# Reciprocal deviation of the layer norms as exp of minus half the logarithm on ScalarE, in place of a power on GpSimd

## The chip, the cores and the metric

The kernel runs on one core of a Trainium2 chip. The metric is the device time of one execution, in microseconds. A core has five engines with their own instruction streams: TensorE (PE), VectorE (DVE), ScalarE (ACT), GpSimd (POOL) and SyncE (SP). They meet at semaphores, and each takes its instructions in the order in which they were written.

## The reference

Four layers of a graph network run over 3,327 nodes with 256 features each (padded to 26 tiles of 128 nodes). Layers 0, 2 and 3 of the reference (called transformer layers 0, 1 and 2 in the kernel) are attention over the neighbours with 8 heads and a feed-forward part:

```python
def layer_norm(x, gamma, beta, eps=1e-05):
    mu = jnp.mean(x, axis=-1, keepdims=True)
    var = jnp.var(x, axis=-1, keepdims=True)
    return (x - mu) * jax.lax.rsqrt(var + eps) * gamma + beta
qkv = layer_norm(x, g1, be1) @ w_qkv
scores = jnp.where(mask, scores, -jnp.inf)
attn = jax.nn.softmax(scores, axis=-1)
x = x + out @ w_proj + b_proj
h2 = layer_norm(x, g2, be2)
x = x + jax.nn.gelu(h2 @ w1 + b1) @ w2 + b2
```

Layer 1 of the reference is a graph-attention layer: rows are averaged over their neighbours with weights, projected, added to x, and normalised by a layer norm again. The whole has seven layer norms over all nodes.

## The kernel before

The kernel has five stages. Nodes are handled in tiles of 128 (one node to a partition) and mostly in pairs of tiles, of which there are 13. A layer norm of a pair has four steps, and the change touches the third:

- VectorE takes the statistics (`statistics`: L229 twice, then L236 and L237), which gives a mean and a variance for each node.
- VectorE's semaphore `variance_0` or `variance_1` tells that they are there. There are two sets of buffers, one for the norm inside a layer (0), one for the norm ahead of the next layer's query, key and value (1).
- `reciprocal_deviation` on GpSimd adds epsilon (L263) and raises to the power of minus one half (L265), on 128 partitions by 2 numbers, and tells `rstd_0` or `rstd_1`.
- VectorE normalises (L254, L255), TensorE turns the result (L281) and ScalarE evicts it, with the norm's scale and bias (L286, L287).

The first stage reads the adjacency matrix, one tile of rows at a time. ScalarE makes bfloat16 rows of it (L476), GpSimd numbers the edges (L680), VectorE finds each node's neighbours (L511 to L547), TensorE turns the rows and ScalarE stores them. Beside it the first norm, query, key and value are computed, a pair of tiles every two steps. ScalarE's and GpSimd's orders follow the loop over tiles.

A transformer layer gathers rows of neighbours by GpSimd's indirect DMAs (L1325, L1330) into a ring of 22 buffers. VectorE multiplies and sums (L1178, L1184), ScalarE takes the Exp (L1126), VectorE weighs the values (L1216, L1225), TensorE adds them up (L1050). The work of the pairs (projection, norm, two feed-forward products with Gelu on ScalarE at L1147, residual) is spread over these steps by a list of ticks, ten to a pair, the same for all engines: norm at tick 2, "deviation" at 3, "normalise" at 5, "turn" at 6, the up-products at 7 and 9. In transformer layer 1 the next layer's norm follows at ticks 16 to 19 ("qkv_deviation" at 17, which is tick 7 of the next pair, ahead of that pair's first up-product).

The graph-attention stage goes in turns of four steps for each pair. In each turn TensorE multiplies the turned adjacency (L1440), turns the mean of the neighbours (L1452) into the bank `ps_t`, from which ScalarE evicts it (L1503), projects it (L1460), turns normalised rows into the same bank (L281), and computes query, key and value of an earlier pair (L305), which ScalarE evicts (L326 and L327 for query and key, L330 for value). "gat_deviation" and "qkv_deviation", of two different pairs, stand in the same step of a turn, behind a "v0" and ahead of a "qk1", "turn_mean" and "mean0":

```python
stages = (..., (2, "turn_mean"), (3, "gat_project"), (4, "gat_norm"), (5, "gat_deviation"), (6, "gat_normalise"), ...,
          (9, "qkv_deviation"), (10, "qkv_normalise"), (11, "qkv_turn"), (12, "qk0"), (13, "v0"), (14, "qk1"), (15, "v1"))
plan = schedule("gat", [(4 * (g + 1) + o, stage, g) for g in range(PAIRS) for o, stage in stages])
```

ScalarE evaluates a curve (Exp, Gelu) from a table. A table load (ACT_TABLE_LOAD) is put into the program wherever the loaded table doesn't have the function that comes next; it is not written in the kernel.

Of the kernel before, what the change touches and what calls it, by code (L numbers as in the profile page):

```python
# [17 lines left out]
P = 128  # L18
# [71 lines left out]
def graph_layers(nc, x_d, adj_d, layers_d, gat_d, out_d, n_real):  # L90
# [31 lines left out]
    with ExitStack() as top:  # L122
# [39 lines left out]
        minus_half = sbuf("minus_half", [P, 2])  # L162
# [14 lines left out]
        for name in (  # L177
                "vector_steps", "pool_steps",
# [14 lines left out]
        vec, psteps = Steps(S["vector_steps"]), Steps(S["pool_steps"])  # L193
# [65 lines left out]
        def reciprocal_deviation(pool, of):  # L259

            k_norm = rstd_n[of].one_more()
            pool.wait_ge(S[f"variance_{of}"], k_norm)
            pool.tensor_scalar(nw_2[:, of, 0, :], mv_2[:, of, :, 1], EPS, None, ALU.add).then_inc(psteps.sem, psteps.one())  # L263
            pool.wait_ge(psteps.sem, psteps.n)
            pool.tensor_tensor(nw_2[:, of, 0, :], nw_2[:, of, 0, :], minus_half[:], ALU.pow).then_inc(S[f"rstd_{of}"], 1)  # L265
# [96 lines left out]
        with ExitStack() as ph:  # L362
# [102 lines left out]
            def first_act(act):  # L465
# [14 lines left out]
                for t in range(T + 4):  # L480
# [16 lines left out]
                    for stage, g in plan.get(t, []):  # L497
                        if stage not in ("qkv_norm", "qkv_normalise"):
                            qkv_act(act, "first", 0, stage, g)
                act.wait_ge(S["scattered"], 16 * T)  # L500
# [141 lines left out]
            def first_pool(pool):  # L642
# [14 lines left out]
                pool.memset(minus_half[:], -0.5).then_inc(S["constants"], 1)  # L657
# [17 lines left out]
                for t in range(T):  # L675
                    b = t % 2
                    pool.wait_ge(S["rows_bf"], t + 1)
                    if t >= 2:
                        pool.wait_ge(S["searched"], t - 1)
                    pool.tensor_tensor(found[b].rearrange("p (s c) -> p s c", c=SEGMENT), adj_b_2[b].rearrange("p (s c) -> p s c", c=SEGMENT),  # L680
                                       iota_s[:].unsqueeze(1).to_broadcast([P, SEGS, SEGMENT]), ALU.mult).then_inc(S["numbered"], 1)
                    if t % 2 == 1:
                        reciprocal_deviation(pool, 1)
# [219 lines left out]
        def transformer_layer(L, table, next_table):  # L903
# [6 lines left out]
            with ExitStack() as ph:  # L910
# [211 lines left out]
                def layer_act(act):  # L1122
# [5 lines left out]
                    def feed_forward(stage, g):  # L1128
# [20 lines left out]
                        elif stage == "gat_turn":  # L1149
                            act.wait_ge(S["t_full"], uses.no("t", phase, stage, g))  # L1150
                            if g > 0:
                                act.wait_ge(S["o0_full"], uses.no("o0", phase, "gat_tile1", g - 1))
                            act.activation(h1T[:].rearrange("p k n -> p (k n)"), ps_t[:], ACT.Copy).then_inc(S["t_free"], 1)
                        elif stage in ("qkv_turn", "qk0", "qk1", "v0", "v1"):
                            qkv_act(act, phase, 2, stage, g)
# [160 lines left out]
                def layer_pool(pool):  # L1316
# [16 lines left out]
                    def feed_forward(stage, g):  # L1333
# [3 lines left out]
                        if stage == "deviation":  # L1337
                            reciprocal_deviation(pool, 0)
                        elif stage == "qkv_deviation":
                            reciprocal_deviation(pool, 1)  # L1340
                        elif stage == "scatter":
# [38 lines left out]
        def gat_layer(next_table):  # L1380
            with ExitStack() as ph:
# [99 lines left out]
                def gat_act(act):  # L1481
# [10 lines left out]
                    def rest(stage, g):  # L1492
# [6 lines left out]
                        elif stage == "turn_mean":  # L1499
# [3 lines left out]
                            act.activation(nbT[:], ps_t[0:GH, 0:2 * P], ACT.Copy).then_inc(S["t_free"], 1)  # L1503
                        elif stage in ("qkv_turn", "qk0", "qk1", "v0", "v1"):
                            qkv_act(act, "gat", 1, stage, g)
# [111 lines left out]
                def gat_pool(pool):  # L1617
# [3 lines left out]
                    for u in range(4 * PAIRS + 16):  # L1621
                        for stage, g in plan.get(u, []):
# [6 lines left out]
                            elif stage == "gat_deviation":  # L1629
                                reciprocal_deviation(pool, 0)  # L1630
                            elif stage == "qkv_deviation":
                                reciprocal_deviation(pool, 1)
# [61 lines left out]
```

## Time and profile before

| | |
|---|---|
| three timed runs | 2149.68, 2154.69, 2160.43 us (median 2154.69) |
| the profiled execution's own time | 2155.97 us |
| its span, from first to last instruction | 2154.2 us |
| TensorE matmuls busy | 1498.6 us (70%) |
| VectorE busy | 1548.9 us (72%) |
| ScalarE busy | 686.1 us (32%) |
| GpSimd busy | 1173.1 us (54%) |
| stages: adjacency and first norm, layer 0, graph attention, layer 1, layer 2 | they begin at about 0, 430, 940, 1130 and 1665 us |

Busy time is the sum of an engine's instructions; waiting isn't in it. The granted clock of TensorE is given as a share of full speed: 0.50 is 1.2 GHz and 1.00 is 2.4 GHz, and a mean over a stretch lies between.

### The profile page before, as it was taken

How to read it: one execution, taken by the hardware profiler on the slowest of the kernel's cores; microseconds unless marked ns; L12 is line 12 of the kernel's file. 1: busy time of each engine (PE TensorE's matmuls, PEld its weight loads, DVE VectorE, ACT ScalarE, POOL GpSimd, SP SyncE). 2: the span in 40 equal slices, each digit the busy share in tenths (PEclk: the TensorE clock that was granted, in tenths of full speed). 3: DMA queues.
4: the chain of work that ended last, by engine and by line, in shares of the span. 5: the costliest groups of instructions: out<-in, count | busy, mean ns of one | idle time of the engine just before them, and what ended most of it. 6: DMA issues, size and time to landing. Idle time of an engine off the chain costs nothing. (4 is left out here: it accounts for less than half of the span.)

```text
span 2154.2 us, 23350 instructions
## 1 busy us (share of the span) xinstructions
PE 1498.6 (70%) x7150; PEld 1106.1 (51%) x7150; DVE 1548.9 (72%) x3743; ACT 686.1 (32%) x1211; POOL 1173.1 (54%) x1196
## 2 busy tenths in 40 slices
PE   3665555117987888739981788888887178878886
PEld 2433333005765666637750566666665046656665
DVE  6999999148778887326644878888751388889881
ACT  5655553002432333212330243244332023223321
POOL 7544552475777666003437566767621737667640
PEclk9766666557888999969995799899999579989988
DMA  9555541184666555044438566756621736576530
GB/s 332 202 195 198 198 166 56 33 289 130 192 182 192 178 173 169 9 133 137 169 126 282 150 191 198 208 186 207 202 67 73 265 124 190 171 196 186 179 112 10
DMA packets 126566, 358.56 MB, mean 166 GB/s; under 512 B 29076, under 2 KB 46744, under 8 KB 123096
## 3 DMA queue, kind: packets, MB, share of 16 engines
q0 software_dynamic: 68336, 223.81, 34.3%
q1 hardware_dynamic: 52872, 129.48, 17.0%
q10 hardware_dynamic: 5216, 3.58, 0.6%
q8 instruction: 64, 1.05, 0.2%
q14 instruction: 78, 0.64, 0.1%
HBM read 293.40 MB, written 63.39 MB: 166 GB/s over the span
## 5 line engine op out<-in xcount | busy, mean ns | idle before, releaser
L1330 POOL DMA_INDIRECT gathered_edges<-node_rows,neighbour_rows x693 | 701.0, 1012 | 214.3 <-issue 199.2
L1050 PE MATMUL ps_a<-gathered_edges,identity_f 128*128 128x256 f32 x882 | 323.3, 482 | 364.2 <-DVE gathered_edges L1216 268.5
L1050 PEld LDWEIGHTS ps_a<-gathered_edges,identity_f 128*128 128x128 f32 x882 | 178.5, 229 | 461.8 <-DVE gathered_edges L1216 285.4
L1084 PE MATMUL ps_w<-ff_input_transposed,w_and_w 128*128 128x256 f32 x1248 | 308.2, 404 | 8.1 <-ACT ff_input_transposed L287 8.1
L1096 PE MATMUL ps_o<-w_and_w,ff_hidden 128*128 128x256 f32 x1248 | 292.9, 387 | 0.0
L305 PE MATMUL ps_o<-w_qkv,qkv_input_transposed 128*128 128x512 f32 (+1 forms) x624 | 274.9, 585 | 21.5 <-issue 20.2
L1084 PEld LDWEIGHTS ps_w<-ff_input_transposed,w_and_w 128*128 128x128 f32 x1248 | 255.5, 207 | 50.2 <-ACT ff_input_transposed L287 10.9
L1178 DVE TENSOR_TENSOR query_times_key<-gathered_edges 128x512 f32<-128x512 f32 (+1 forms) x441 | 270.1, 616 | 15.2 <-DMA gathered_edges<-node_rows,neighbour_rows 7.2
L1184 DVE TENSOR_REDUCE edge_scores<-query_times_key 128x16 f32<-128x512 f32 (+1 forms) x441 | 268.3, 610 | 2.5
L1216 DVE TENSOR_TENSOR gathered_edges<-gathered_edges,ps_q 128x512 f32<-128x512 f32 (+1 forms) x441 | 267.5, 607 | 2.9 <-ACT ps_q L1126 2.0
L1096 PEld LDWEIGHTS ps_o<-w_and_w,ff_hidden 128*128 128x128 f32 x1248 | 237.3, 193 | 40.4 <-issue 9.0
L680 POOL TENSOR_TENSOR w_and_w<-adj_rows_bf,column_in_segment 128x3328 bf16<-128x3328 bf16 x26 | 168.6, 6487 | 108.7 <-DVE edge_candidates L511 97.1
L263 POOL TENSOR_SCALAR reciprocal_deviation<-mean_and_variance 128x2 f32<-128x2 f32 x91 | 25.7, 283 | 346.7 <-DVE mean_and_variance L237 346.1
L305 PEld LDWEIGHTS ps_o<-w_qkv,qkv_input_transposed 128*128 128x128 f32 x624 | 134.9, 229 | 106.4 <-issue 96.4
L1147 ACT ACTIVATE ff_hidden<-ps_w,bias_and_norm_columns 128x256 f32<-128x256 f32 x312 | 127.8, 471 | 154.0 <-PE ps_w L1084 153.5
L1126 ACT ACTIVATE ps_q<-exponents 128x72 f32<-128x72 f32 (+4 forms) x78 | 18.7, 240 | 490.9 <-DVE exponents L1205 490.7
L1225 DVE TENSOR_TENSOR gathered_edges<-gathered_edges 128x256 f32<-128x256 f32 x330 | 139.6, 423 | 9.3
L522 DVE TENSOR_TENSOR edge_candidates<-edge_candidates 128x104 f32<-128x104 f32 x26 | 136.2, 5239 | 0.9
L448 PE MATMUL ps_w<-identity_bf,adj_rows_bf 128*128 128x128 bf16 x676 | 63.2, 255 | 95.7 <-ACT x_plus_bias L495 48.9
L511 DVE MAX8 edge_candidates<-w_and_w 128x8 f32<-128x256 bf16 x338 | 115.7, 409 | 17.6 <-POOL w_and_w L680 17.6
L281 PE MATMUL ps_t<-identity_f,normalised 128*128 128x128 f32 x312 | 65.1, 347 | 62.0 <-DVE normalised L255 61.5
L448 PEld LDWEIGHTS ps_w<-identity_bf,adj_rows_bf 128*128 128x128 bf16 x676 | 48.2, 114 | 104.9 <-ACT x_plus_bias L495 53.0
(171 smaller groups left out, 1933.0 us busy)
## 6 DMA issues: line engine op xcount, KB each, us to landing
adj_rows<-adj_in SPq DMA_DIRECT2D x26, 1664.0 KB, 7.4
node_rows<-kvq_to_store SPq DMA_DIRECT2D x52, 384.0 KB, 2.5
gathered_edges<-node_rows,neighbour_rows POOLq DMA_INDIRECT x693, 3.8
adj_transposed_in<-adj_transposed SPq DMA_DIRECT2D x26, 416.0 KB, 3.2
own_rows_by_place<-kvq_to_store SPq DMA_DIRECT2D x26, 384.0 KB, 3.1
gathered_edges<-own_rows_by_place SPq DMA_DIRECT2D x26, 384.0 KB, 4.4
node_rows<-x_nodes SPq DMA_DIRECT2D x52, 128.0 KB, 2.6
w_and_w<-L_w SPq DMA_DIRECT2D x6, 1024.0 KB, 13.4
```

The lines of the kernel that those rows point to most:

```text
L305: m = pe.matmul(ps_o[:, c0 // 512, 0:c1 - c0], h1T[:, k, i * P:(i + 1) * P], w_qkv[:, k, c0:c1], start=(k == 0), stop=(k == KD - 1))
L522: dve.tensor_tensor(cand[:, 0, :], cand[:, 0, :], cand[:, 1, :], ALU.add).then_inc(vec.sem, vec.one())
L680: pool.tensor_tensor(found[b].rearrange("p (s c) -> p s c", c=SEGMENT), adj_b_2[b].rearrange("p (s c) -> p s c", c=SEGMENT), iota_s[:].uns ...
L1050: pe.matmul(ps_a[:, 0:D], identf[:], ring[:, k % RING, 0, D:2 * D], start=(j == 0), stop=(j == duos[t] - 1)).then_inc(S["spread"], 1)
L1084: m = pe.matmul(ps_w[:, c % 2, j * 2 * P:(j + 1) * 2 * P], w_1[:, k, f * P:(f + 1) * P], h2T[:, k, :], start=(k == 0), stop=(k == KD - 1))
L1096: m = pe.matmul(ps_o[:, 1, i * D:(i + 1) * D], ffh[:, f, i * P:(i + 1) * P], w_2[:, f, :], start=False, stop=(i == 1 and f == KF - 1))
L1147: a = act.activation(ffh[:, f, :], src, ACT.Gelu_apprx_tanh, bias=cols[:, cb1 + f:cb1 + f + 1])
L1178: dve.tensor_tensor(prod[:, k % 2, 0:n, :], ring[:, k % RING, 0:n, 0:D], q, ALU.mult).then_inc(S["product"], 1)
L1184: dve.tensor_reduce(score[:, t % 2, first_slot(j) * HEADS:(first_slot(j) + n) * HEADS], prod[:, k % 2, 0:n, :].rearrange("p i (h c) -> p ( ...
L1216: last = dve.tensor_tensor(v, v, w.unsqueeze(3).to_broadcast([P, n, HEADS, HD]), ALU.mult)
L1225: last = dve.tensor_tensor(of[:, 0, :], of[:, 0, :], of[:, 1, :], ALU.add)
L1330: pool.indirect_dma_start(ring[:, k % RING, i, :], None, halves_d[table], bass.IndirectOffsetOnAxis(ap=nbr_row[:, t, c:c + 1], axis=0)).th ...
```

## The change

The addition and the power on GpSimd are replaced by two ScalarE activations, Ln with epsilon as its bias, then Exp with scale minus one half. The calls move from GpSimd's order to ScalarE's, into the same steps of the same plan. In the first stage the call stands at the end of every second step of ScalarE's loop.

```diff
-        def reciprocal_deviation(pool, of):
+        def reciprocal_deviation(act, of):
             k_norm = rstd_n[of].one_more()
-            pool.wait_ge(S[f"variance_{of}"], k_norm)
-            pool.tensor_scalar(nw_2[:, of, 0, :], mv_2[:, of, :, 1], EPS, None, ALU.add).then_inc(psteps.sem, psteps.one())
-            pool.wait_ge(psteps.sem, psteps.n)
-            pool.tensor_tensor(nw_2[:, of, 0, :], nw_2[:, of, 0, :], minus_half[:], ALU.pow).then_inc(S[f"rstd_{of}"], 1)
+            act.wait_ge(S[f"variance_{of}"], k_norm)
+            act.activation(nw_2[:, of, 0, :], mv_2[:, of, :, 1], ACT.Ln, bias=eps_col[:]).then_inc(logs.sem, logs.one())
+            act.wait_ge(logs.sem, logs.n)
+            act.activation(nw_2[:, of, 0, :], nw_2[:, of, 0, :], ACT.Exp, scale=-0.5).then_inc(S[f"rstd_{of}"], 1)
@@ first stage, ScalarE's loop over tiles
+                    if t < T and t % 2 == 1:
+                        if t == 1:
+                            act.wait_ge(S["constants"], N_CONST)
+                        reciprocal_deviation(act, 1)
@@ first stage, GpSimd
-                pool.memset(minus_half[:], -0.5).then_inc(S["constants"], 1)
+                pool.memset(eps_col[:], EPS).then_inc(S["constants"], 1)
-                    if t % 2 == 1:
-                        reciprocal_deviation(pool, 1)
@@ transformer layer, ScalarE (and out of GpSimd's order)
+                        elif stage == "deviation":
+                            reciprocal_deviation(act, 0)
+                        elif stage == "qkv_deviation":
+                            reciprocal_deviation(act, 1)
@@ graph attention, ScalarE (and out of GpSimd's order)
+                        elif stage == "gat_deviation":
+                            reciprocal_deviation(act, 0)
+                        elif stage == "qkv_deviation":
+                            reciprocal_deviation(act, 1)
```

## Rows read from the trace of the kernel before

**Rows 1.** Busy by stretch: stretch, us, busy of PE, PEld, DVE, ACT, POOL, clock, DMA, GB/s
```profile
975.00:1130.00 155.00, 145.04 (x912) 103.19 (x909) 93.46 (x330) 50.15 (x139) 65.57 (x90) 0.97 0.41 144
...
988.70:995.40 6.70, 6.70 (x21) 4.00 (x21) 4.28 (x7) 0.99 (x2) 2.97 (x3) 0.50 0.20 66
```

**Rows 2.** Groups by line, GpSimd: busy us, mean ns, idle before
```profile
L263 POOL TENSOR_SCALAR reciprocal_deviation<-mean_and_variance 128x2 f32<-128x2 f32 x91 | 25.7, 283 | 346.7 <-DVE mean_and_variance L237 346.1
...
L265 POOL TENSOR_TENSOR reciprocal_deviation<-reciprocal_deviation,minus_half 128x2 f32<-128x2 f32 x91 | 67.8, 745 | 7.6
```

**Rows 3.** Groups by line, VectorE's products
```profile
L1178 DVE TENSOR_TENSOR query_times_key<-gathered_edges 128x512 f32<-128x512 f32 (+1 forms) x441 | 270.1, 616 | 15.2 <-DMA gathered_edges<-node_rows,neighbour_rows 7.2 <-DMA gathered_edges<-own_rows_by_place 2.4 <-DMA gathered_edges<-node_r
```

**Rows 4.** Groups by line, ScalarE's table loads in the layers
```profile
L1147 ACT ACT_TABLE_LOAD x63 | 80.8, 1283 | 1.1
...
L1126 ACT ACT_TABLE_LOAD x61 | 78.3, 1283 | 9.1 <-PEq L1366 8.0
```

**Rows 5.** Timeline of ScalarE, layer 2: start us, us, what, idle before
```profile
1985.61 1.28 ACT L1126 ACT_TABLE_LOAD   x1
...
1986.90 0.22 ACT L1126 ACTIVATE ps_q<-exponents 128x56 f32<-128x56 f32 x1
...
1992.37 1.28 ACT L1126 ACT_TABLE_LOAD   x1
...
2001.15 0.25 ACT L1126 ACTIVATE ps_q<-exponents 128x96 f32<-128x96 f32 x1 [7.50 <-DVE exponents L1205]
```

**Rows 6.** Timeline of all engines, one turn of graph attention
```profile
1043.93 0.38 ACT L330 ACTIVATE kvq_to_store<-ps_o 128x256 f32<-128x256 f32 x1 [1.12 <-PE ps_o L305]
...
1044.15 0.22 POOL L263 TENSOR_SCALAR reciprocal_deviation<-mean_and_variance 128x2 f32<-128x2 f32 x1 [5.28 <-DVE mean_and_variance L237]
...
1046.78 0.38 ACT L326 ACTIVATE kvq_to_store<-ps_o 128x256 f32<-128x256 f32 x1 [2.47 <-PE ps_o L305]
...
1048.11 0.38 ACT L1503 ACTIVATE neighbour_transposed<-ps_t 64x256 f32<-64x256 f32 x1 [0.67 <-PE ps_t L1452]
...
1048.78 0.60 PE L281 MATMUL ps_t<-identity_f,normalised 128*128 128x128 f32 x4
...
1049.31 1.13 PE L1460 MATMUL ps_w<-gat_wp,neighbour_transposed 64*128 64x256 f32 x4
...
1050.37 1.28 PE L1440 MATMUL ps_q<-h_parts_and_one,adj_transposed_in 128*128 128x193 bf16 x13
...
1051.49 1.91 PE L305 MATMUL ps_o<-w_qkv,qkv_input_transposed 128*128 128x512 f32 x4
...
1055.43 0.38 ACT L330 ACTIVATE kvq_to_store<-ps_o 128x256 f32<-128x256 f32 x1 [1.12 <-PE ps_o L305]
```

**Rows 7.** Timeline of TensorE, an earlier turn
```profile
986.97 0.41 PE L1452 MATMUL ps_t<-identity_f,neighbour_mean 128*64 128x128 f32 x2 [1.63 <-DVE neighbour_mean L1576]
...
988.50 1.95 PE L1460 MATMUL ps_w<-gat_wp,neighbour_transposed 64*128 64x256 f32 x4
...
990.38 2.29 PE L1440 MATMUL ps_q<-h_parts_and_one,adj_transposed_in 128*128 128x193 bf16 x13
...
992.46 3.41 PE L305 MATMUL ps_o<-w_qkv,qkv_input_transposed 128*128 128x512 f32 x4
```

**Rows 8.** Timeline of ScalarE, first stage
```profile
126.61 0.56 ACT L286 ACTIVATE qkv_input_transposed<-ps_t,bias_and_norm_columns 128x256 f32<-128x256 f32 x1 [5.64 <-PE ps_t L281]
```

**Rows 9.** Timeline of VectorE, layer 2
```profile
1997.79 0.15 DVE L237 BATCH_NORM_AGGREGATE mean_and_variance<-norm_statistics 128x2 f32<-128x6 f32 x1
...
2003.17 0.41 DVE L254 TENSOR_SCALAR normalised<-x_nodes,mean_and_variance,reciprocal_deviation 128x256 f32<-128x256 f32 x1
```

**Rows 10.** Timeline, end of layer 1
```profile
1628.80 0.56 ACT L287 ACTIVATE ff_input_transposed<-ps_t,bias_and_norm_columns 128x256 f32<-128x256 f32 x1
...
1631.44 0.84 ACT L1147 ACTIVATE ff_hidden<-ps_w,bias_and_norm_columns 128x256 f32<-128x256 f32 x2 [2.08 <-PE ps_w L1084]
...
1655.14 0.41 DVE L254 TENSOR_SCALAR normalised<-x_nodes,mean_and_variance,reciprocal_deviation 128x256 f32<-128x256 f32 x1 [1.15 <-POOL reciprocal_deviation L265]
```

More of the change, by code:

```diff
@@ L161, in graph_layers @@
         nw_2 = sbuf("reciprocal_deviation", [P, 2, 1, 2])
-        minus_half = sbuf("minus_half", [P, 2])
+        eps_col = sbuf("epsilon", [P, 1])
         psum = lambda n, shape: top.enter_context(nc.psum_tensor(n, shape, F32))
@@ L177, in graph_layers @@
         for name in (
-                "vector_steps", "pool_steps",
+                "vector_steps", "logarithm",
                 "w_main", "w_qkv", "w_gat", "x_landed_0", "x_landed_1", "adj_landed_0", "adj_landed_1",
@@ L192, in graph_layers @@
         s_ring = [top.enter_context(nc.semaphore(f"edges_landed_{i}")) for i in range(RING)]
-        vec, psteps = Steps(S["vector_steps"]), Steps(S["pool_steps"])
+        vec, logs = Steps(S["vector_steps"]), Steps(S["logarithm"])
         uses = Uses()
@@ L1336, in feed_forward @@
                         row = lambda j: rows[:, j, :].unsqueeze(1).to_broadcast([P, 2, D])
[L1337 to L1341, printed above, removed]
+                        if stage == "scatter":
                             for i in range(2):
@@ L1628, in gat_pool @@
                                 pool.tensor_tensor(xb[:, 0], xp, row(0), ALU.add).then_inc(S["xbp"], 1)
[L1629 to L1632, printed above, removed]
                             elif stage == "gat_scale":
```

## The prediction

> **What bounds the kernel now.** I read the engine totals first: no engine is full over the span (VectorE 72%, TensorE 70%), so each stage has to be read alone. Then the table of stretches [rows 1]: in the turns of the graph-attention stage TensorE works 145 of 155 us, at a granted clock of 0.97, so what holds TensorE there lengthens the kernel one for one. Then the groups of the operations that leave: 91 additions of 283 ns and 91 powers of 745 ns on GpSimd, before which GpSimd stood 346.7 us for the variance [rows 2]. That looks like much and is not: what could be late because GpSimd stood is a gather, and VectorE waited 15.2 us in all for gathered rows before its products [rows 3]. Last, the groups of ScalarE's table loads: 63 before Gelu, 61 before Exp, 1.283 us each [rows 4]. ScalarE is busy 32% of the span; this says nothing, since the new pairs stand in its order, and only their place in a turn decides.
>
> **What one new pair costs.** A timeline of ScalarE in the last layer shows the price and how much of it can be early [rows 5]: the load starts at 1985.61, the Exp at 1986.90, so a change of function costs 1.29, with the next start 1.30; and the load of 1992.37 ran although its Exp waited until 2001.15, so a load doesn't wait for the data. Exp of 56 columns took 0.22 us; no row shows Ln or two columns, and I take 0.25 for each of Ln and Exp (between 0.15 and 0.35). How many loads a pair brings no row shows either. At the low end Ln and Exp come out of one table: no load where pairs follow one another. At the high end each of the two needs its own: a load before Ln, which may be early, and one between Ln and Exp, which can't. I take the high end, by the nearest rows: Exp and Gelu take one at each change. Then the path from variance to result is 0.25 + 1.30 + 0.25 = 1.8 us, where GpSimd took 1.0 (0.28 + 0.74) and its gaps [rows 2].
>
> The Trainium skill, ScalarE: Activation LUTs, What ACT_TABLE_LOAD costs, puts a drain of some 1.38 us beside the load's 1.283, 2.66 us in all. Rows 5 agree with the 1.283 and show no drain: the Exp starts 0.01 us behind the load. By the page each load would be that much dearer, and the time some 60 us longer than forecast (estimate: four loads in eleven turns); I give it 0.02.
>
> **Graph attention, 26 pairs.** One turn is repeated every 11.50 us (1043.93 to 1055.43) [rows 6]. In ScalarE's order both pairs stand behind the eviction of v0 (L330, ends 1044.31) and ahead of that of the second query and key tile (L326, L327) and of the turned mean (L1503, ended 1048.49). GpSimd's first addition starts 1044.15, so the variances are there. New: 1044.31 + four loads (5.2) + four activations (1.0) = 1050.5, + 0.66 for L326 and L327 (1046.78 to 1047.44, which is 0.67 before 1048.11) + 0.38 = 1051.55. The turned mean is 3.06 us late. TensorE can't go round it: its next transposes (L281, 1048.78) write the bank that L1503 frees, and the projection (L1460) reads what it wrote. From there to the next v0 eviction it is 6.94 us (1048.49 to 1055.43) of mostly TensorE work, which stays. So a turn goes from 11.50 to 14.56. VectorE's two normalises are held too, but what is late behind them is behind the same wait.
>
> The clock follows. TensorE, which had hardly a gap in this turn, now stands some 3 us in each. Earlier in this stage it stood 1.63 us for the mean and a little after it, and the granted clock fell to 0.50, the 1.2 GHz level, from 988.7 to 995.4 [rows 1, 7]. The same work then took 1.95, 2.29 and 3.41 us [rows 7] where the later turn has 1.13, 1.28 and 1.91 [rows 6]: 3.33 us more. Whether that comes in every turn or in none I can't read; bounds 0 and 3.3 a turn, and I take half, 1.65. A turn is thus 4.7 us longer. Of the 13 turns ten have both pairs and all of this, and two more (no v0 before, or no turned mean behind) I count half: 11 x 4.7 = +52 us. Bounds: 11 x 3.06 = 34 and 11 x 6.4 = 70.
>
> **The other 65 pairs.** In the first stage the 13 pairs and their loads (3.1 us) hold ScalarE every second tile. ScalarE stands 5.64 us for TensorE's transposes later in the same turn [rows 8], so the lag is gone, and the normalise stands a whole step of the loop later. Cost 0; without that cover 13 x 3.1 = 40.
> In the three layers a pair for the second norm is queued ahead of the softmax Exp, which then needs no load of its own. From variance (1997.94) to normalise (2003.17) there are 5.2 us [rows 9] against 1.8. Queued behind it are only the copy of x and the Exp, whose exponents come later. Cost 0, except at each layer's end, where the chain is bare: VectorE waited 1.15 us for GpSimd there [rows 10], now about 2.0, +0.85 for each layer, 2.5 in all.
> Layer 1 has the pair of the next layer's norm too, ahead of the Gelu of the first up-product, and with it three loads (Ln, Exp, Gelu) where one had been done early. Mid-layer they fit the slack. In the last pair they don't: ScalarE is free at 1629.36, so load, Ln, load, Exp, load end at 1633.8, and the Gelu of 1631.44 [rows 10] is 2.4 late; +2.4, and +1 for small lags of the Exps in mid-layer.
>
> **What is given back.** GpSimd no longer stands before the gathers for the variance. But each pair of tiles still has a scatter or store in GpSimd's order, which waits for a later result, so the gathers come a few us earlier at best. Bounds 0 and 15.2 us [rows 3]; most of the listed wait is under a microsecond a time, and I take 3.
>
> **Sum.** 52 + 2.5 + 3.4 - 3 = +55. The profiled execution took 2155.97 us (span 2154.2 and 1.8 around it), so 2211; the median of the three timed runs is 1.3 lower, so I predict 2210.
>
> **Rivals.** *One table for both* (the change does less harm than its loads). No load falls between Ln and Exp; in a turn of rows 6 ScalarE has 1.0 us more and 2.47 idle before 1046.78. The path is 0.5 instead of 1.0 us, the layers gain at their ends, and 3 to 6 us of gathers are given back: 2150. For it: nothing in the rows forbids it. Against it: every change between two curves in rows 4 and 5 has its load. 0.11.
> The Trainium skill says so, in ScalarE: Activation LUTs, Table sets: the hidden batching unit: natural_log_exp_and_others has exp and ln, one load for both. No run here has shown it yet; by it the time would be this rival's.
> *GpSimd's release decides* (the other side). If the loads hide in graph attention, because TensorE finds other work, all 15.2 us of late gathers [rows 3] go: 2155 - 15 = 2140, faster. The point from which it decides is a turn that stays below 11.7 us. Against it: the turned mean has no second bank. 0.03.
> *The clock falls in every turn*: 11 x 6.4 = 70 instead of 52, 2229. For it: rows 7. Against it: that stretch was already short of work. 0.20. *The clock holds*: 34 instead of 52, 2192: 0.20. The forecast itself, 2200 to 2222: 0.44. With the drain's 0.02 that is all.
>
> **Range and chances.** What this kernel's measurement can tell from no change is about 0.5%, or 11 us. Slower by more: forecast, both clock cases and the drain, 0.86. Within 0.5%: one table, 0.11. Faster: 0.03. The range leaves out one table and the drain and takes both clock cases with 8 us beside them, since the two activations may be 0.1 shorter or longer (4 x 0.1 x 11 = 4 us) and layer 1 may cost some more: 2184 to 2238.
>
> **What would show it.** Right: 26 loads of each kind at the two new activations in graph attention; turns of 14.5 to 18 us there and the stage 35 to 70 us longer; the largest new wait on TensorE there is the transposes' on the turned mean's eviction; first stage and layers 0 and 2 within 2 us. Wrong: no load between Ln and Exp; turns of 11.5 us; an engine in the layers that waits for the new Exp in mid-layer.

## The result, and the profile after

The changed kernel takes 2214.47 us (2212.43 to 2217.22, 4 runs), the kernel before 2156.06 us beside it: 1.0266 times as long, with a 95% interval of 1.0243 to 1.0288. The single times of one kernel differ by up to 1% (0.5% here), so ratios are read with their intervals, and differences of stages between two profiles with care. The experiments found two things in which profiles of one kernel differ.

The page of the profiled execution (2215.66 us, span 2213.9) has the new work in these lines: the totals by engine (busy, share of the span, instructions), then groups by line (busy, mean ns of one, idle before).

```profile
PE 1528.3 (69%) x7150; PEld 1123.6 (51%) x7150; DVE 1553.2 (70%) x3743; ACT 921.8 (42%) x1544; POOL 1063.2 (48%) x1014
...
L1184 DVE TENSOR_TENSOR query_times_key<-gathered_edges 128x512 f32<-128x512 f32 (+1 forms) x441 | 269.6, 616 | 9.8 <-DMA gathered_edges<-own_rows_by_place 3.8
...
L263 ACT ACT_TABLE_LOAD x91 | 116.8, 1283 | 1.6
L265 ACT ACT_TABLE_LOAD x91 | 116.8, 1283 | 1.6
```

Each of the 91 pairs loads two tables: 182 loads, 233.6 us of ScalarE. With the loads that Gelu and the softmax's Exp need there are 277, against 126 before. ScalarE was busy for 686 us before and is for 921.8 now. The products' wait for gathered rows went from 15.2 [rows 3] to 9.8 us.

Where the 59.7 us more of the span are, from the starts of the stages in both traces: the first stage up to the first product -3.3, layer 0 +0.4, the graph-attention stage from its first kept sum to the first product of the next layer +61.6 (193.1 to 254.7), layer 1 -0.6, from layer 1 to layer 2 +2.9, layer 2 -1.1. The rest lies in stretches of a microsecond or less.

One turn of graph attention after the change, from the timeline of ScalarE and TensorE (start us, duration us, what, idle before it and what ended that). It answers to [rows 6].

```profile
1047.78 0.38 ACT L330 ACTIVATE kvq_to_store<-ps_o 128x256 f32<-128x256 f32 x1 [1.12 <-PE ps_o L305]
...
1048.18 1.28 ACT L263 ACT_TABLE_LOAD   x1
...
1049.48 0.29 ACT L263 ACTIVATE reciprocal_deviation<-mean_and_variance,epsilon 128x2 f32<-128x2 f32 x1
...
1049.79 1.28 ACT L265 ACT_TABLE_LOAD   x1
...
1051.08 0.20 ACT L265 ACTIVATE reciprocal_deviation<-reciprocal_deviation 128x2 f32<-128x2 f32 x1
1051.30 1.28 ACT L263 ACT_TABLE_LOAD   x1
...
1051.55 0.38 PE L1454 MATMUL ps_t<-identity_f,neighbour_mean 128*64 128x128 f32 x2
...
1052.60 0.30 ACT L263 ACTIVATE reciprocal_deviation<-mean_and_variance,epsilon 128x2 f32<-128x2 f32 x1
1052.91 1.28 ACT L265 ACT_TABLE_LOAD   x1
1054.21 0.20 ACT L265 ACTIVATE reciprocal_deviation<-reciprocal_deviation 128x2 f32<-128x2 f32 x1
1054.32 0.37 ACT L326 ACTIVATE kvq_to_store<-ps_o 128x256 f32<-128x256 f32 x1
...
1054.85 0.37 ACT L1505 ACTIVATE neighbour_transposed<-ps_t 64x256 f32<-64x256 f32 x1
...
1055.36 0.63 PE L281 MATMUL ps_t<-identity_f,normalised 128*128 128x128 f32 x4 [2.57 <-ACT neighbour_transposed L1505]
```

Read it from below: TensorE (PE) stood 2.57 us before its transposes (L281), for the eviction of the turned mean (L1505). The mean had been turned since 1051.93. Its eviction could not start, because ScalarE was in the middle of load, Ln, load, Exp, load, Ln, load, Exp, with gaps of 0.02 us at most from 1048.18 to 1054.41. The Exp starts 0.01 us behind its load: no drain is to be seen. Among TensorE's waits in this stage that one is new and the largest in the turns (us in total, times, longest; before, it was 0.6 us, once):

```profile
PE ps_t L281 <- ACT neighbour_transposed L1505: 30.0, 11, 3.5
```

The same stage by stretches (stretch, us, busy of PE, PEld, DVE, ACT, POOL, granted clock, DMA share, GB/s): a turn before the change, then one after it at full clock and one in which the clock fell.

```profile
1048.11:1059.61 11.50, 11.50 (x79) 8.50 (x78) 7.48 (x27) 3.92 (x11) 5.12 (x8) 1.00 0.53 190
```
```profile
1105.42:1119.69 14.27, 11.70 (x78) 8.43 (x78) 8.71 (x29) 9.71 (x21) 3.23 (x3) 1.00 0.40 134
1023.35:1040.58 17.23, 14.66 (x78) 10.36 (x78) 8.71 (x29) 9.70 (x20) 3.23 (x3) 0.80 0.33 111
```

The fall costs 2.96 us (3.33 in [rows 6, 7]), all of it TensorE's: 11.70 us of work become 14.66. Before, eight turns in a row took 11.50. In this execution four of the same eight took 17.2 to 17.4 us at a clock of 0.80, one 15.9 at 0.89, and three 14.3 at 1.00. The turn ahead of them took 17.7 us at 0.78; there the clock had fallen before the change too (14.68 us at 0.77).

### The profile page after: what moved, and what is told of

Read it like the earlier page. It is cut to its first block and busy times, and to the rows that moved or that the text cites. A ratio compares the mean times of both kernels' runs of the same rounds, so it can differ in the third digit from the quotient of the medians.

```text
span 2213.9 us, 23502 instructions
## 1 busy us (share of the span) xinstructions
PE 1528.3 (69%) x7150; PEld 1123.6 (51%) x7150; DVE 1553.2 (70%) x3743; ACT 921.8 (42%) x1544; POOL 1063.2 (48%) x1014
## 5 line engine op out<-in xcount | busy, mean ns | idle before, releaser
L1336 POOL DMA_INDIRECT gathered_edges<-node_rows,neighbour_rows x693 | 688.4, 993 | 227.0 <-issue 200.7
L305 PE MATMUL ps_o<-w_qkv,qkv_input_transposed 128*128 128x512 f32 (+1 forms) x624 | 290.1, 612 | 23.5 <-issue 18.8
L305 PEld LDWEIGHTS ps_o<-w_qkv,qkv_input_transposed 128*128 128x128 f32 x624 | 141.8, 241 | 115.8 <-issue 105.4
L515 DVE MAX8 edge_candidates<-w_and_w 128x8 f32<-128x256 bf16 x338 | 115.8, 408 | 17.5 <-POOL w_and_w L684 17.5
L326 ACT ACTIVATE kvq_to_store<-ps_o 128x256 f32<-128x256 f32 x78 | 29.8, 381 | 210.1 <-PE ps_o L305 210.1
```

The lines of the kernel that those rows point to most:

```text
L305: m = pe.matmul(ps_o[:, c0 // 512, 0:c1 - c0], h1T[:, k, i * P:(i + 1) * P], w_qkv[:, k, c0:c1], start=(k == 0), stop=(k == KD - 1))
L1336: pool.indirect_dma_start(ring[:, k % RING, i, :], None, halves_d[table], bass.IndirectOffsetOnAxis(ap=nbr_row[:, t, c:c + 1], axis=0)).th ...
```

## Experiments

All are compared with the kernel before on the same chip: behind each median stand its ratio to that kernel and, in brackets, the 95% interval. "Turn" is the time from one eviction of a turned mean to the next, and GAT is the graph-attention stage.

### Which stage pays

**GAT back on GpSimd.** The 26 pairs of the graph-attention stage are a power again; first stage and layers stay on ScalarE.

```diff
@@ gat_act
-                        elif stage == "gat_deviation":
-                            reciprocal_deviation(act, 0)
...
@@ gat_pool
+                            elif stage == "gat_deviation":
+                                deviation_by_power(pool, 0)
+                            elif stage == "qkv_deviation":
+                                deviation_by_power(pool, 1)
```

> The changed kernel with the 26 pairs of the GAT stage back on GpSimd (add, power); first stage and the three layers keep Ln and Exp on ScalarE. Theory A (the whole loss is the GAT stage's, where TensorE and ScalarE run in turn): 2214.5 less the 61.6 us that the GAT stage grew by, so 2153 us (2149 to 2157), with 52 loads of a table fewer (277 to about 225) and the GAT stage back at 193 us. Rival B (the loads cost the layers too, and the gain in the first stage only hides it): 2158 or more, and the layers' ends stay 5 us or more longer than before. Rival C (the GAT stage is long because of what the stages ahead of it leave, not because of its own pairs): above 2190.

Measured 2160.77 us, 1.0003 (0.9986 to 1.0021), with 225 loads; the stage took 191.4 us. The number lies above theory A's 2149 to 2157 us and in rival B's 2158 or more; but the kernel before took 2158.82 beside it, and B's other sign, layers' ends 5 us or more longer, did not come (layer 1 to layer 2 115.8 us for 111.9). So the mechanism of theory A holds: without its own 26 pairs nothing is left of the loss.

**Only GAT on ScalarE.** The reverse edit: the two branches in gat_pool go, those in gat_act come back, and first stage and layers take the power.

> The kernel before with only the 26 pairs of the GAT stage as Ln and Exp on ScalarE; first stage and layers keep the power on GpSimd. Theory A: the GAT stage's 61.6 us on top of 2156, so 2217 us (2213 to 2222), 126 + 52 = 178 loads of a table, the first stage without its gain of 3.3 us. Rival B (the loss is spread over the stages, or hangs on all 277 loads): 2200 or less. The two runs together say whether the parts add up: the first and this one should lie on either side of before and after by the same amounts.

Measured 2208.32 us, 1.0215 (1.0179 to 1.0250), 178 loads, the stage 246.8 us. So the 26 pairs are most of the loss. It is 49.5 us and not the 61 expected, between the ranges of theory A and rival B. The changed kernel, run again beside others, shows how far one kernel's times spread:

> The changed kernel itself once more, beside the others on one chip. Theory A (the whole is the sum of the parts, GAT alone at 1.0215, first stage and layers at 1.0003): 1.022 times before, 2206 us at this chip's 2158.8. Rival B (the parts cost more together than alone): 1.026 or more, as in the first comparison.

Measured 2216.38 us (2202.53 to 2223.46), 1.0277 (1.0244 to 1.0309). One kernel on one chip, and its single times lie 21 us apart. The profiled one took 2202.5: its graph-attention stage 243.8 us, with two turns of 17.3 and 17.6 us and two of 15.9, where the first profile had 254.7 and five long turns. So how often the clock falls differs between two profiles of one kernel. That it spread the four times is not shown: the three slower ones have no profile, and their clock over the span was 0.819 to 0.823, not below the 0.818 of the profiled one. The ratio is the one that rival B named (1.026 or more); by these runs the parts add up within that scatter (1.0215 + 0.0003 against 1.0266 and 1.0277, intervals that meet at 1.0244 to 1.0250), no closer.

### What in it is paid: loads

**Two loads a turn.** The same four activations in another order, Ln, Ln, Exp, Exp.

```diff
                         elif stage == "gat_deviation":
-                            reciprocal_deviation(act, 0)
+                            k_zero = logarithm_of_variance(act, 0)
+                            if g > 0:
+                                deviation_of_logarithm(act, 1, k_log[0])
+                            deviation_of_logarithm(act, 0, k_zero)
                         elif stage == "qkv_deviation":
-                            reciprocal_deviation(act, 1)
+                            k_log[0] = logarithm_of_variance(act, 1)
...
```

> The changed kernel with the two pairs of a GAT turn taken as Ln, Ln, Exp, Exp, so that the automatic placement of tables has two loads in a turn instead of four (277 to about 253 in all); nothing else moves. Theory A (each load on the path costs its 1.28 us, and the idle time of TensorE decides its clock): turns of 14.26 - 2.56 = 11.7 us at full clock, and the clock falls in few of them; from the full-clock turns alone 2214.5 - 9 x 2.6 = 2191, with the 3.2 us that a fallen clock costs in about six turns gone as well 2172; I take 2178 (2168 to 2190). Rival B (the pairs' waits and the order cost, not the loads): 2200 or more. Rival C (two pairs tied together wait for the later of the two variances): gain under half, 2190 to 2205.

Measured 2167.81 us, 1.0027 (1.0007 to 1.0047): some 50 us less than the change (2.4% by the ratios), more than expected. The steady turn is 11.50 us again, as before, with TensorE busy all through it at full clock:

```profile
1056.01:1067.52 11.51, 11.51 (x80) 8.51 (x79) 8.62 (x28) 7.05 (x19) 3.23 (x3) 1.00 0.55 193
```

The loads are not free outside these turns: the stage took 202.1 us for 193.1 before, 6.8 of it from the last turned mean to the last v1 eviction (29.6 for 22.7). That is as much as the 9 us by which this kernel lies over the one before.

**One table, everywhere.** Tables placed by hand, one of them for Ln and Exp, in the same order of work.

```diff
             act.wait_ge(S[f"variance_{of}"], k_norm)
+            use_table(act, LOG_EXP)
             act.activation(nw_2[:, of, 0, :], mv_2[:, of, :, 1], ACT.Ln, bias=eps_col[:]).then_inc(logs.sem, logs.one())
...
+        def use_table(act, name):
+
+            if table_in[0] != name:
+                act.preload_act_table_set(name)
+                table_in[0] = name
```
The softmax's Exp takes `LOG_EXP` too, and Gelu its own, likewise behind their waits.

> The changed kernel with its tables placed by hand: one table that holds both logarithm and exponential serves Ln, Exp and the softmax's Exp, and only Gelu has another; the same Ln and Exp, in the same places of ScalarE's order. About 135 loads instead of 277, one in the GAT stage instead of 52. Theory A (the price is the loads, 1.28 us each, four to a GAT turn; the arithmetic itself is 0.29 + 0.20 us against 1.0 on GpSimd): GAT turns back at 11.5 us or under, 2150 us (2145 to 2155), faster than before. Rival B (the price is that a late engine's queue carries the pair: the two waits and the order on ScalarE): turns of 12.5 us or more, 2168 or more. Rival C (the layers' growth goes too): the layers' ends lose another 1 to 3 us, 2147.

Measured 2172.30 us, 1.0057 (1.0039 to 1.0076). Half of theory A came true: 135 loads, GAT turns of 11.50 us, that stage at 190.9 us. But the kernel is slower than before, and its time that of rival B, whose turns of 12.5 us did not come. The profile has the first stage 5.9 us longer up to the first product, and layer 1 439.0 us instead of 429.4. To part the two, the first stage went back to GpSimd:

```diff
-                    if t < T and t % 2 == 1:
...
-                        reciprocal_deviation(act, 1)
@@ first_pool
+                    if t % 2 == 1:
+                        deviation_by_power(pool, 1)
```

> Layers and GAT stage as the changed kernel has them, but with one table for logarithm and exponential placed by hand; the first stage's 13 pairs stay a power on GpSimd. Theory A (the three parts add up: the layers bring the 6.3 us that the layers alone brought, the GAT stage at 11.50 us a turn nothing, the first stage nothing): 0.997 times before, 2153 us at this chip's 2159.7 (2149 to 2158). Rival B (one table costs layer 1 the 9.6 us by which it was longer in the kernel with one table everywhere): 1.001 to 1.004. Rival C (fewer loads in the layers bring more still): 0.995 or less.

Measured 2164.44 us, 1.0029 (1.0015 to 1.0044): rival B. Layer 1 took 440.6 us, against 426.0 in the kernel that has the same pairs with the automatic tables (below). In the three kernels with hand-placed tables layer 1 took 439.0, 440.6 and 441.2 us, in the eight with these pairs and automatic ones 423.5 to 428.9. The groups of ScalarE in layer 1 point to the cause. First the automatic placement, layers alone (count, busy, mean | idle before, and what ended it):

```profile
L264 ACT ACT_TABLE_LOAD x22 | 28.2, 1283 | 0.4
L266 ACT ACT_TABLE_LOAD x22 | 28.2, 1283 | 0.4
L1157 ACT ACT_TABLE_LOAD x20 | 25.7, 1283 | 0.4
```

Then one table placed by hand, not in the first stage:

```profile
L282 ACT ACT_TABLE_LOAD x41 | 52.6, 1283 | 82.2 <-PE ps_w L1108 39.4 <-DVE exponents L1236 36.4 <-DVE mean_and_variance L238 5.8
```

There are 41 loads instead of 73, but they stood 82.2 us for data, and the automatic ones 0.4 us each group. I had put each load between the wait and its activation, so it starts when the data are there and can delay Gelu or Exp by its 1.28 us; the automatic load runs ahead of the wait. So this run is no fair trial of one table in the layers. In graph attention, where no load is left after the first, it is one. One table with its loads ahead of the waits was not tried, so that their place is the cause is argued and not shown. The first stage's 5.9 us are another matter: they come with its slow pace (see the run with the first stage only).

**Three loads a turn**, in that last kernel: one pair with two tables of its own, the other with the common one.

```diff
                         elif stage == "gat_deviation":
-                            reciprocal_deviation(act, 0)
+                            reciprocal_deviation(act, 0, (LOG_EXP, LOG_EXP))
                         elif stage == "qkv_deviation":
-                            reciprocal_deviation(act, 1)
+                            reciprocal_deviation(act, 1, ("natural_log", "exp_and_others"))
```

> The same kernel with three real loads in each GAT turn instead of none: Ln and Exp of the one pair each with a table of its own, the other pair with the common one. Theory A (a turn is the longer of 11.50 us, which TensorE sets, and a ring over ScalarE that takes 14.26 us with four loads and 1.28 less with each one fewer, 12.98 with three): turns of 12.98 us at full clock, some of them longer by the fall of the clock; (12.98 - 11.50) x 11 = 16 us over the kernel without loads, and up to 15 more if the clock falls in half of them: ratio to before 1.005 to 1.012. Rival B (loads only cost where all four meet, that is by pairs): turns of 11.5 us, 0.997. Rival C (the tables' order matters, not their number): 14.26 us, 1.018 or more.

Measured 2195.02 us, 1.0176 (1.0145 to 1.0207), above theory A's 1.005 to 1.012. But seven of the eight steady turns are to the digit what theory A says, 12.98 us, and not rival C's 14.26 (the eighth took 14.65 at a clock of 0.88); one of them:

```profile
1042.41:1055.40 12.99, 11.70 (x78) 8.43 (x78) 8.71 (x29) 8.42 (x20) 3.23 (x3) 1.00 0.44 148
```

The total is 30.6 us over the kernel without loads, double the lower figure that I gave: the long turns at the stage's start (16.84 for 14.68, 10.67 for 7.76), the last turn (14.4 for 9.4) and the stretch behind it (29.9 for 22.7), which I had not counted, took the rest.

So at full clock loads and turns go together: none 11.50, two 11.50, three 12.98, four 14.26 us. A turn is the longer of TensorE's 11.50 us and a ring over ScalarE that takes 9.13 us and 1.283 for each load (14.26 - 4 x 1.283; three give 12.98, as measured; two 11.70, two tenths over what the run shows). In the steady turns the first two loads are free, the third costs 1.48 us and the fourth its whole 1.28.

### What in it is paid: the clock

**A filled gap.** Four loads a turn as in the change, and 20 matmuls that nothing reads where TensorE waits.

```diff
+                    FILL = 20
...
+                            if stage == "qkv_turn":
+                                if g == 0:
+                                    pe.wait_ge(S["h_total_kept"], 1)
+                                for m in range(FILL):
+                                    pe.matmul(ps_a[:, 0:GW], ones[:], gh[:, m, :], start=True, stop=True)
                             qkv_pe(pe, "gat", 1, stage, g)
```

> The changed kernel with 20 matmuls of 128x193 bf16 more in each GAT turn (98 ns each in the trace of after, so 1.96 us), into a bank that nothing reads, where TensorE waits 2.57 us for the turned mean; the pairs stay on ScalarE with four loads a turn. Theory A (the idle time of TensorE brings its clock down, and the fallen clock costs the 3.0 to 3.4 us by which six of the ten full turns are longer than 14.26 us): all turns 14.3 us, 6 x 3.1 = 19 us less than after, ratio to before about 1.018 (1.015 to 1.021). Rival B (the clock falls by another cause, or falls all the same, and the fill then runs at half speed on the path): ratio 1.026 or more, turns of 17 us and longer. Rival C (the first turns were slow for their data, not for the clock): turns 3 to 6 stay at 17.4 us with a clock at full.

Measured 2192.12 us, 1.0162 (1.0136 to 1.0189), 24 us less than the changed kernel beside it. More work on TensorE made the kernel faster. From the fourth to the eleventh, every turn took 14.26 us (the third, 17.84 us at a clock of 0.77, stays; rival C does not hold, since the fourth and the fifth got shorter). The timeline of TensorE with the fill, and two turns of that kernel:

```profile
1043.33 1.87 PE L1470 MATMUL ps_a<-h_parts_and_one,ones 128*128 128x193 bf16 x20
1046.06 0.63 PE L281 MATMUL ps_t<-identity_f,normalised 128*128 128x128 f32 x4 [0.85 <-ACT neighbour_transposed L1511]
```
```profile
1031.29:1045.55 14.26, 13.41 (x98) 10.16 (x98) 8.71 (x29) 9.70 (x21) 3.23 (x3) 1.00 0.40 134
1059.81:1074.07 14.26, 13.41 (x98) 10.16 (x98) 8.71 (x29) 9.70 (x21) 3.22 (x3) 1.00 0.39 134
```

The clock stays at 1.00 in the eight steady turns. That parts the loss by the medians: about 24 us are the fallen clock, which followed TensorE's gaps; the other 32, which the fill leaves, are the ring, with the start and the end of the stage in them. The 24 are rough: the stage itself is 235.9 us with the fill, 18.8 less than in the first profile of the changed kernel and 7.9 less than in the second.

### The parts that were to cost nothing

**Layers only** (52 pairs on ScalarE; the other 39 are the power of before, in their old places).

> The kernel before with only the three layers' 52 pairs as Ln and Exp on ScalarE. Theory A (the layers hide the pairs, apart from their ends): the end of layer 1 up to layer 2 grows by 3 to 4 us and the other two ends by 1 at most, so +3 to +5 over before, with 126 + 91 loads at most. Rival B (no stage but the GAT pays): within 1 us of before. Rival C (ScalarE's queue delays Gelu or the softmax's Exp, and TensorE with them): +10 or more, in the middle of the layers.

Measured 2153.38 us, 0.9974 (0.9957 to 0.9990): faster by 6 us, which none of the theories had. The profiles put it in layer 2 (387.5 us; 389.1, 390.5 and 392.5 in the three kernels whose layers use GpSimd) and in layer 1 (426.0 against 429.4, 430.2 and 430.2). In the seven other kernels with these pairs on ScalarE and automatic tables layer 1 took 423.5 to 428.9 us and layer 2 385.2 to 389.4, so the gain varies by several us. Why GpSimd's free time is worth more than its 5.4 us of gather waits was not followed up.

**First stage only** (13 pairs; those of the layers and of GAT are a power).

> The kernel before with only the first stage's 13 pairs as Ln and Exp on ScalarE. In the profiles so far the lists' scatter, which ends the first stage, starts at 375.9 and 377.4 us in two kernels with this first stage, but at 386.7 in a third with the same one, and at 384.9 with one table; with the power on GpSimd it starts at 382.8 and 383.7. Theory A (the stage has two paces, decided by whether VectorE's small operations fall under GpSimd's 6.5 us ones, and the change only shifts how often each is met): single times in two groups some 9 us apart, 2150 to 2153 and 2159 to 2165, the median 2160. Rival B (the gain seen in the first profile is the change's): all times 2 to 6 us under before. Rival C (the 26 loads cost the stage): all of them over before, 2160 to 2166.

Measured 2162.69 us, 0.9995 (0.9968 to 1.0022). The ten times stand in two groups, 2143.0 to 2150.2 (three) and 2158.9 to 2165.4 (seven); two groups are what theory A has, though the lower lies under its 2150 to 2153. Two profiles of kernels with the same first stage show the two paces. This one ran the slow pace, 28.3 us for two blocks (tiles of adjacency rows; VectorE, groups of the first 390 us):

```profile
L535 DVE TENSOR_TENSOR edge_candidates<-edge_candidates 128x104 f32<-128x104 f32 x26 | 142.4, 5475 | 0.9
```

and the changed kernel, run again, the fast one, 27.3 us:

```profile
L526 DVE TENSOR_TENSOR edge_candidates<-edge_candidates 128x104 f32<-128x104 f32 x26 | 80.7, 3104 | 0.9
L547 DVE TENSOR_SCALAR is_edge<-node_and_neighbours 128x24 f32<-128x24 f32 x26 | 61.4, 2361 | 0.9
```

An addition of 104 columns takes 3.1 to 5.5 us on average, where an equal-sized match-and-replace takes 0.25. The timelines show with what it meets: in the kernel before, GpSimd's product and VectorE's addition.

```profile
257.13 6.49 POOL L680 TENSOR_TENSOR w_and_w<-adj_rows_bf,column_in_segment 128x3328 bf16<-128x3328 bf16 x1 [6.95 <-DVE edge_candidates L511]
```
```profile
257.32 6.42 DVE L522 TENSOR_TENSOR edge_candidates<-edge_candidates 128x104 f32<-128x104 f32 x1
```

Both end together, 0.12 us apart. Of the 26 products of that kernel 21 hold this addition (6.42 us each) and two the comparison (5.0 us). MAX8, the match-and-replace and the batch-norm statistics run inside the product at their usual 0.41, 0.25 and 0.41 us. The paces differ in which operation is held: in the fast one twelve additions and eleven comparisons. The Trainium skill knows this, in SBUF — State Buffer, Who interferes with whom: VectorE and GpSimd share a pair of ports that one of them locks for a whole instruction. The trace agrees for the operations named. The first profile's "gain" of 6.9 us at the end of this stage was the fast pace. The change does not bring it each time, but it was seen with the change alone: of the seven profiles with these pairs on ScalarE and the product whole, four ran the fast pace (scatter at 375.9 to 377.4 us) and three the slow one (384.9 to 386.8); the five with the power on GpSimd all ran the slow one, with the scatter at 382.5 to 383.7. The first product came at 456.5 to 457.7 us in those four, at 465.7 to 466.0 in those three and at 458.1 to 460.8 in the five. On the whole it came to nothing (0.9995).

**The product in four pieces**, with the layers' pairs on ScalarE.

```diff
-                    pool.tensor_tensor(found[b].rearrange("p (s c) -> p s c", c=SEGMENT),
...
+                    for s0, s1 in ((0, 4), (4, 8), (8, 11), (11, SEGS)):
+                        o = pool.tensor_tensor(found[b].rearrange("p (s c) -> p s c", c=SEGMENT)[:, s0:s1],
...
+                    o.then_inc(S["numbered"], 1)
```

> The kernel before with the layers' 52 pairs on ScalarE (0.9974 times before by itself) and with GpSimd's 128x3328 product in the first stage cut into four of 6.49 / 4 = 1.6 us each; the first stage's pairs stay a power on GpSimd. Theory A (a small operation of VectorE waits until the one operation of GpSimd that it met has ended, as 21 of 26 do for 6.4 us): VectorE's long operations fall to 2 us or less and the first stage gets shorter, by 26 x 3 = 80 us at most, by nothing if VectorE then only loses the same time in four pieces; I take 20 us less. Rival B (VectorE is shut out for as long as GpSimd has any work queued, whatever its pieces): operations of 6.4 us stay, the stage's length too, 0.997.

Measured 2100.68 us, 0.9741 (0.9709 to 0.9772): the fastest kernel of the study, 58 us under the one before, where theory A had taken 20. The layers' pairs have a part in it: against the kernel with these alone the cut brings some 50 us by the ratios (0.9741 for 0.9974) and 58.2 by the spans of the two profiles. The scatter starts at 322.4 us instead of 382.8. The groups of the first 390 us, GpSimd's product and VectorE's two small operations:

```profile
L691 POOL TENSOR_TENSOR w_and_w<-adj_rows_bf,column_in_segment 128x1024 bf16<-128x1024 bf16 (+1 forms) x104 | 180.6, 1766 | 98.6 <-ACT adj_rows_bf L485 98.6
```
```profile
L531 DVE TENSOR_TENSOR edge_candidates<-edge_candidates 128x104 f32<-128x104 f32 x26 | 39.1, 1502 | 0.9
...
L552 DVE TENSOR_SCALAR is_edge<-node_and_neighbours 128x24 f32<-128x24 f32 x26 | 18.8, 722 | 0.9
```

GpSimd works 12 us longer (180.6 for 168.6), and no operation of VectorE in this stage lasts 3 us any more (the longest 2.15), where 23 did. VectorE is held for one piece, not for the queue.

**The same cut, with the first stage's pairs on ScalarE as well.**

> The same cut in four, with first stage and layers' pairs both on ScalarE (GAT on GpSimd). Uncut, this arrangement has single times in two groups, about 2151 and 2158 to 2164, as the first stage runs at 27.3 or 28.3 us for two blocks. Theory A (the two paces come of where VectorE's small operations meet GpSimd's 6.49 us one): with pieces of 1.6 us the two groups go, all times within 5 us of each other, and the scatter starts within 2 us of the kernel with the cut and the pairs on GpSimd. Rival B (the two paces are of TensorE, its clock, or of the transfers): two groups 8 us apart stay.

Measured 2138.18 us, 0.9908 (0.9883 to 0.9933), and the scatter at 370.1 us: 47.7 us later than with the power on GpSimd. I had expected 2. The times (2132.4 to 2148.3) spread over 16 us, so theory A's 5 us did not come. Two blocks take 27.3 us in this profile, as in the fast pace uncut, though VectorE is no longer held for more than 2.1 us at a time, and 23.7 with the power on GpSimd. So 27.3 us is also what this arrangement takes without a long hold; what sets the fast pace of the uncut kernels stays open. The timeline, ScalarE first, then VectorE and GpSimd:

```profile
246.72 0.38 ACT L335 ACTIVATE kvq_to_store<-ps_o 128x256 f32<-128x256 f32 x1 [3.76 <-PE ps_o L314]
...
247.39 1.28 ACT L264 ACT_TABLE_LOAD   x1
...
250.29 0.20 ACT L266 ACTIVATE reciprocal_deviation<-reciprocal_deviation 128x2 f32<-128x2 f32 x1
250.40 2.96 ACT L485 ACTIVATE adj_rows_bf<-adj_rows 128x3328 bf16<-128x3328 int32 x1
```
```profile
250.53 0.41 DVE L255 TENSOR_SCALAR normalised<-x_nodes,mean_and_variance,reciprocal_deviation 128x256 f32<-128x256 f32 x1 [6.45 <-ACT reciprocal_deviation L266]
```
```profile
253.44 2.12 POOL L695 TENSOR_TENSOR w_and_w<-adj_rows_bf,column_in_segment 128x1024 bf16<-128x1024 bf16 x1 [9.61 <-ACT adj_rows_bf L485]
```

The pair stands in ScalarE's order behind an eviction that waits 3.76 us for TensorE, then takes 3.1 us; VectorE stood 6.45 us for it, and the next adjacency rows (L485), for which GpSimd stood 9.61, come after it. Once VectorE is no longer held by the 6.49 us product, the pair on ScalarE is in the path of each second block.

## Why the prediction was right, and where not

- **Loads and the price of a pair: right.** The high end was taken, and each of Ln and Exp loads its own table: one load start to the next activation 1.30 us, Ln 0.29, Exp 0.20 where 0.25 was taken for each. The path is 1.80 us. By the Trainium skill's ScalarE: Activation LUTs, Table sets: the hidden batching unit, Ln and Exp need one load between them; the automatic placement does not do that here (182 loads for 91 pairs), and a hand-placed common table does (135 in all, none between Ln and Exp). The rival built on it, 2150 us, is refuted for this kernel; the one-table kernel that was run took 2172, 5.9 us of it in the first stage, with its slow pace, and 9.6 in layer 1, probably for the place of its loads.
- **The drain: refuted.** 0.01 us behind the load.
- **The turn of graph attention: right in mechanism, 0.3 us too long.** 14.56 predicted, 14.26 measured: from v0's eviction to that of the turned mean 7.06 us for 7.24, the rest 7.20 for 7.32. The wait named, the transposes behind the turned mean's eviction, is TensorE's largest new one there: 30.0 us in eleven waits.
- **The clock: the direction right, the size by luck.** 1.65 us a turn was the middle between two bounds, 0 and 3.3, and nothing in the rows chose it. A fallen clock costs 2.96 in the turn shown, and it comes in some turns and not in others. The eight steady turns averaged 16.00 us in the first profile, 1.74 over 14.26, and 15.05 in the second, 0.79 over it. That the clock follows TensorE's gaps the filled gap shows; which turns it takes stays open.
- **The count of turns: right by two errors.** The eight steady turns gave +36.0 us, the one ahead of them, whose clock had fallen before too, +3.0, the last +5.3, the start +3.4; the end of the stage, from the last turned mean to the last v1 eviction, gave +12.8 (22.7 to 35.5), which the count of eleven had not taken up. These make 60.4 of the 61.6 in the first profile; the second had 50.7, for 52. So eleven turns at 4.7 us stood for eight at 4.5 and for ends that were not counted.
- **First stage, cost 0: right in the median (0.9995), for another reason.** The named cover was ScalarE's idle 5.64 us. The pairs showed no cost while GpSimd's 6.49 us product held VectorE. The stage was to stay within 2 us and was 3.3 shorter in the first profile, by its pace. The bound given for a missing cover, 40 us, is near what came once that was cut (37.5 us between the medians, 47.7 at the scatter), partly by luck: it was 13 times the pair's 3.1 us, and the scatter moved by 3.7 us for each pair.
- **The layers: too dear.** +2.5 +3.4 -3 = +2.9 was forecast; the layers alone gave -6.3. The step at the end of layer 1 is there (110.5 to 111.9 us up to layer 2 with the pairs on GpSimd, 112.2 to 116.5 with them on ScalarE), the gain is larger than the 3 us given back.

The forecast of 2210 is 4.5 us under the median, with the stage's end and the layers' gain missing from it in opposite directions. The 2150 and the 2140 of the rivals needed turns of 11.5 us; the change had none in its steady part.

## What to carry to other kernels

Two functions in turn on ScalarE cost a table load each time, and what that does is read from the ring that the loads stand in: count the microseconds that the bounding engine leaves (two loads free in the steady turns here, each further one 1.3 to 1.5 us a turn, and at the ends of the stage none free), then group the functions (Ln, Ln, Exp, Exp) before anything else. Gaps given to TensorE cost twice here, by their length and by the clock behind them, so a fill can pay. When a stage shows no effect, find out what hid it: here it was, as far as the two cut kernels show, a 6.5 us operation of GpSimd that held up VectorE, and cutting it in four gained some 50 us, nearly what the change lost.

## What the runs showed of the hardware that was not expected

- How much a lock of GpSimd on VectorE can hold: 23 operations of 5 to 6.4 us, 145 us of a first stage of 460, in the kernel before. With the product in pieces (1.77 us on average, the longest 2.2) none took 3 us, and the scatter started 60.4 us earlier.
- A table load by itself waits for nothing (0.4 us idle for a group of 22); placed by hand behind a wait it waits with it (82.2 us for 41).
- 20 matmuls of waste in each turn, 1.87 us, kept the granted clock at 1.00 in the eight steady turns, of which four had fallen to a mean of 0.80 and one to 0.89 without them in one profile, one and two in the other.
- The same kernel on the same chip took from 2202.5 to 2223.5 us, with its granted clock over the whole span between 0.818 (the fastest run) and 0.823. In two profiles of it the turns in which the clock falls were not the same.
